# A wait on the up matmuls of the shared units ahead of each of POOL's last dispatches

## What was changed

Before each dispatch, POOL computes at build time a count n from batch and rank, and where n is positive it waits until `SH["up_mm"]` has reached it, that is, until n shared units have had their up matmuls.

```diff
         B1 = 11
         S_UNROLL = 5
         POOL_LAG = 11
+        PACED = 10
         AFTER_COUNT = 5
...
             def scatter_to(k):
                 def part(b, u):
 
+                    n = (b - PACED) * TOPK + k - 2
+                    if n > 0:
+                        pool.wait_ge(SH["up_mm"], min(n, 2 * B1))
                     if u == 0:
                         pool.wait_ge(S["slot_ready"], b + 4)
                         pool.wait_ge(S["weights_set"], b + 4)
```

## The program it belongs to

```python
x = x + xattn(layernorm(x), ctx)               # 16 batches, [128 x 256] each
xt = layernorm(x).reshape(2048, 256)
scores = softmax(xt @ Wg.T)                    # 16 experts in 4 groups
topi = top 4 experts of the best 2 groups; weights = scores[topi]
h = silu(xt @ W1[e].T) * (xt @ W3[e].T)        # 176 hidden, experts e = 0..15
y = sum over the 4 chosen experts of weight * (h @ W2[e].T)
z = silu(xt @ Ws1.T) * (xt @ Ws3.T) @ Ws2.T    # shared part, 352 hidden
out = x + y + z
```

## The kernel as it stood

| | |
|---|---|
| timed runs | 464.65, 466.83, 470.1 us, median 466.83 us |
| profiled execution | 459.79 us, of which span of the instructions 457.8 us |
| granted TensorE clock, mean | 0.818 |
| busy share of the span | PE 73%, PEld 50%, DVE 60%, ACT 46%, POOL 51% |
| dispatches of line 1351 | 64, 65.4 us busy, 1021 ns mean |

### One profiled run, no edit

The page is one execution under the profiler, slowest core; times in us unless marked ns, Lnnn a source line. Parts: engine busy times, 40 slices in busy tenths (PEclk is TensorE's granted clock), DMA queues, the critical chain, the costliest instruction groups (busy, mean ns, idle before and its releaser), DMA issues.

```text
span 457.8 us, 9903 instructions
## 1 busy us (share of the span) xinstructions
PE 332.7 (73%) x2379; PEld 229.9 (50%) x2380; DVE 275.3 (60%) x976; ACT 210.1 (46%) x553; POOL 235.2 (51%) x284
## 2 busy tenths in 40 slices
PE   0788897977888732575099797988988798897830
PEld 0565575655566521243066465665656566574510
DVE  4488879867886883552044454555545455563686
ACT  2466765555454422331145354555555445564510
POOL 2567765588888888717500054554554445453000
PEclk9998766566555555887589999999999989999975
DMA  8713123133333342317340155555555545512994
GB/s 291 246 57 102 64 62 103 56 120 106 119 106 106 115 150 108 116 67 257 124 84 0 32 125 134 126 128 114 125 131 123 118 114 131 129 42 61 348 349 161
DMA packets 82055, 57.79 MB, mean 126 GB/s; under 512 B 58858, under 2 KB 75501, under 8 KB 82032
## 3 DMA queue, kind: packets, MB, share of 16 engines
q1 hardware_dynamic: 63600, 39.60, 30.6%
q0 software_dynamic: 6912, 17.84, 11.0%
q10 hardware_dynamic: 11520, 0.09, 1.5%
HBM read 24.58 MB, written 24.53 MB: 107 GB/s over the span
## 4 chain that ended last, share of the span: by engine, by line
PE 44%; POOL 17%; DVE 12%; issue 12%; another core or an unknown queue 5%; DMA 5%; ACT 2%; SPq 1%; DVEq 0%; POOLq 0%; ACTq 0%
PE bank L715 18%; PE bank L730 12%; POOL slot_rows L1351 6%; DVE x_all L1278 4%; PE bank L723 3%; POOL v L1331 3%; DMA x_all<-x_dram 3%; POOL r L1333 2%; PE bank L721 2%; DMA w<-ranked 2%; PE bank L597 2%; POOL x_all L1313 2%; PE bank L642 1%; PE bank L623 1%
## 5 line engine op out<-in xcount | busy, mean ns | idle before, releaser
L1378 POOL DMA_INDIRECT ranked<-ctx_all x80 | 79.1, 989 | 114.5 <-ACT ctx_all L576 75.4
L730 PE MATMUL bank<-w,hT 128*128 (+3 forms) x560 | 82.3, 280 | 11.2 <-DVE hT L1263 5.8
L715 PE MATMUL bank<-w,ctx_all 128*128 x480 | 85.5, 315 | 1.6 <-issue 1.3
L1351 POOL DMA_INDIRECT slot_rows<-rows_all,slot_k x64 | 65.4, 1021 | 25.6 <-issue 16.7
L1145 DVE SCALAR_TENSOR_TENSOR hid<-bank,silu 128x176 f32<-128x176 f32 x112 | 38.2, 341 | 67.1 <-ACT silu L528 42.9
L528 ACT ACTIVATE silu<-bank 128x176 f32<-128x176 f32 x112 | 35.4, 316 | 75.5 <-PE bank L715 32.2
L730 PEld LDWEIGHTS bank<-w,hT 128*128 128x128 f16 (+1 forms) x560 | 52.5, 100 | 29.9 <-issue 16.5
L533 ACT ACTIVATE hh<-hid 128x176 f16<-128x176 f32 x112 | 39.0, 348 | 39.4 <-DVE hid L1145 31.2
L721 PE MATMUL bank<-hal,hh 128*128 128x128 f16 x112 | 25.2, 225 | 41.5 <-DVE hh L1150 22.5
L715 PEld LDWEIGHTS bank<-w,ctx_all 128*128 128x128 f16 x480 | 43.0, 98 | 20.8 <-issue 3.4
L1263 DVE COPY hT<-bank 128x384 f16<-128x384 f16 x80 | 28.6, 357 | 36.7 <-PE bank L723 22.1
(11 more groups left out here) (139 smaller groups left out, 607.4 us busy)
## 6 DMA issues: line engine op xcount, KB each, us to landing
wst<-w_dram SPq DMA_DIRECT2D x18, 608.0 KB
w<-ranked SPq DMA_DIRECT2D x16, 512.0 KB, 8.8
slot_rows<-pad_rows SPq DMA_DIRECT2D x17, 144.0 KB
x_all<-x_dram SPq DMA_DIRECT2D x4, 512.0 KB, 7.9
out_dram<-x_all SPq DMA_DIRECT2D x4, 512.0 KB, 4.2
ctx_all<-ctx_dram SPq DMA_DIRECT2D x1, 1536.0 KB, 10.7
ctx_all<-slot_rows SPq DMA_TRANSPOSE x80
ctx_all<-slot_rows ACTq DMA_DIRECT2D x80, 1.0 KB
```

Source lines behind the costliest of these rows:

```text
L715: i = mm(U[j][:, 0:UP1], xt(2 * part + k), w[:, span(wcol + wpart * WH + k * UP1, UP1)], start=k == 0 and (wpart, part) == (0, 0), stop=k ...
L730: i = mm(y[:, 0:T], hT[0:rows, j, k * P:(k + 1) * P], w[0:rows, span(col, T)], start=start and n == 0, stop=stop and n == len(parts) - 1)
L1351: G.indirect_dma_start(scatter_rows, bass.IndirectOffsetOnAxis(ap=slot_k[:, b * TOPK + k:b * TOPK + k + 1], axis=0), rows32[:, b * ROW32:( ...
L1378: G.indirect_dma_start(ranked, bass.IndirectOffsetOnAxis(ap=pair(m)[1], axis=0), y_sb[:, m % YR, :], None, bounds_check=(TOPK + 1) * TOKEN ...
```

## Measured

The kernel now needs 4.0% less time.

Four timed runs of the changed kernel give a median of 446.06 us (444.69 to 448.04) against 466.78 us (464.65 to 470.1) of the kernel before: a ratio of 0.9604, 95% interval 0.9557 to 0.9651 (the medians divide to 0.956, its lower end). The forecast was 447.6 us. The profiled execution took 445.92 us with a span of 443.8 us, clock 0.813 in the mean, against 459.79, 457.8 and 0.818.

What follows compares the result with a forecast made beforehand. It took bursts of POOL dispatches, one per 1.26 us, delaying reports to be the bound. Gains of 2.5 and 17.5 less 0.8 make 19.2 us: 466.83 - 19.2 = 447.6 us, range 439 to 461.

Steps and rivals of the forecast that it cites:

- What bounds the kernel: Stage S: indirect dispatches from POOL, one per 1.26 us kept up for about ten, make reports of finished work late.
- First burst, 2.5 us: Dispatches from 181.18 to 196.16 us: two now wait, burst ends earlier, unit 3's silu 2.5 us sooner; bounds 0 and 6.5.
- The clock, for which nothing was counted: First burst: PE's clock may stay up over a shorter hole; no gain was counted for it.
- Second burst, 17.5 us: Units 8 to 11, one dispatch per unit: 6.3 us instead of 23.8, gain 17.5 us.
- The lower bound: Second burst: if each of three units pays the 3.27 us stall beside padding blocks, only 7.7 us are gained.
- Units 5 to 8, and 11 to 20: Units 5 to 8 keep their spacing, 2.5 us earlier; units 11 to 20 lose 0.8 us to dispatches beside them.
- The handover, 6.0 us under 6.55: From unit 20's end to tile 0: dispatch and load take 6.0 us, 6.55 available; nothing lost, at most 1 us.
- The sum, 19.2 us: Whole kernel: 2.5 + 17.5 - 0.8 = 19.2 us gained, profiled execution from 459.79 to 440.6.
- the argument from stage E: Stage E dispatches 1.96 us apart in the mean, 1.61 inside a run, PE 87% busy: 1.6 us or slower is harmless.
- Another cause: Rival on both holes: something other than the bursts makes them; 467 us, no change; chance 0.08.
- The padding does not let go: Rival on the second burst: several dispatches still go beside faster padding blocks; gain 9.4, 457.4 us; chance 0.14.
- Dispatch and report hold each other up: Rival from unit 5 to 20: each unit pays in turn, a loss above 1.4 us per unit; 495 us; chance 0.10.

Runs made afterwards that it cites:

- experiment 4: Kernel before, no waits, one small power operation (0.57 us) on POOL ahead of each dispatch of batches 9 to 15: 444.07 us, ratio 0.9562.
- experiment 5: Kernel before plus 16 extra back-to-back indirect dispatches after 12 units, 128 bytes for each of 128 rows, to a tensor nobody reads: 492.32 us.
- 6: Kernel before plus 16 extra back-to-back indirect dispatches after 12 units, whole rows of 1152 bytes, to a tensor nobody reads: 491.80 us.
- experiment 1: Kernel before, with SP writing its padding blocks only after all 64 dispatches have landed: 463.88 us, ratio 0.9987.
- experiment 7: Kernel before plus 16 extra plain DMAs, without index, from POOL's queue after 12 units, each 128 pieces of 128 bytes: 465.92 us.
- experiment 10: Changed kernel plus the 0.57 us spacer operation ahead of the dispatches of batches 9 to 11: 452.4 us, ratio 0.9737.
- experiment 3: Changed kernel keeping only the first five waits, those of batches 10 and 11: 461.94 us, ratio 0.9945 (0.9894 to 0.9997).
- experiment 8: Kernel before, no waits, one short scale-and-add ahead of each of the last 28 dispatches, one per 1.52 us: 441.26 us, ratio 0.957.
- experiment 12: Changed kernel with every wait asking for one unit more, the last for unit 21: 445.55 us.

## Afterwards

### Why the prediction was right

*What bounds the kernel.* Right, and now shown from three sides: the holes go when the dispatches are spread with no other change (experiment 4), a new hole comes where a new burst is put (5 and 6), and the padding (1), the bytes (6) and transfers on POOL's queue as such (7) are out. What the prediction had too long is "kept up for about ten": in experiment 5 a report is late after three dispatches, in experiment 10 beside four.

*First burst, 2.5 us.* Right in size: unit 5 starts at 200.00 (forecast 199.4; 201.90 before), 1.9 us earlier in this execution, and the five waits alone give 2.4 us between medians, with the wide interval of experiment 3. The 2.5 is a middle value between bounds of 0 and 6.5, so its size is no test of the mechanism. The burst that is left still makes unit 3 late by 3.1 us. The clock, for which nothing was counted, gave nothing: over 181 to 197 us it is 0.61 in the mean, 0.82 before, and up matmuls of a unit take up to 1.97 us there at its lower level, 1.06 at the upper.

*Second burst, 17.5 us.* Right, at the upper value: unit 8 to unit 11 takes 5.5 us (forecast 6.3, before 23.8), a gain of 18.3. The sixteen waits alone give 15.5 us between medians. The lower bound put a stall of 3.27 us down to the padding; in experiment 1, with no padding beside, a stall of 2.54 us stands at the same place in the burst, before the transposes at 215.34.

*Units 5 to 8, and 11 to 20.* Units 5 to 8 were to keep their spacing; they take 8.5 us instead of 7.7: TensorE is idle for 0.86 and 1.97 us before the transposes of units 4 and 6, 0.28 and 1.56 before. The 0.8 us loss of units 11 to 20 did not come: 15.86 us with a dispatch beside each, 15.88 before. The window over units 10 to 20 shows PE 98% busy at full clock:

```profile
212.00:232.00 20.00, 19.55 (x158) 13.00 (x157) 10.49 (x40) 11.92 (x35) 11.11 (x12) 1.00 0.31 108
```

*The handover, 6.0 us under 6.55.* It was hidden, but it measures 6.54 us, and the half microsecond of margin is gone. Unit 20 ends at 230.91 and tile 0 starts 6.54 us later, as before, but the chain of waits (start, length, what) now runs through it:

```profile
231.19 2.46 DMA slot_rows<-rows_all,slot_k
...
233.72 0.31 SPq L354
...
234.18 2.75 DMA ctx_all<-slot_rows
236.93 0.52 issue
```

The load took the 2.75 us that were estimated at 2.7. From unit 20's end to the load's issue it was 3.27 us, 3.29 in the sum; the 0.52 us at the end had no term. Still the handover costs nothing: in experiment 8, whose last dispatch was done 4.8 us before unit 20's matmuls ended, tile 0 follows unit 20 by 6.55 us too. Its earlier tile 0, 235.59, comes from an earlier unit 20. Work and load now end together, so that any later last dispatch shows, as in experiment 12.

*The sum, 19.2 us.* Tile 0 moved 19.46 us. That this is so near is in part luck: the first burst and units 5 to 8 gave 0.6 and 0.7 us less than forecast, the second burst and units 11 to 20 0.8 us more each. The medians of the timed runs differ by 20.7 us, the ratio gives 18.5 (16.3 to 20.7), the profiled execution moved 13.9: stage E took 5.4 us more in it. That is where the argument from stage E was too strong. The prediction called one dispatch per 1.6 us harmless there; it went by a mean and by one gap of 1.61 us, where the same trace has gaps down to 1.29 us and one late report, and it had one execution, the shortest stage E of the study. In the others, experiments 5 and 6 aside, silu waits for late reports two to nine times from 236 us on, mostly some 2 us each. Of the eight in experiment 10, seven stand behind dispatches 1.41 and 1.51 us apart, as POOL's timeline shows for the one at 302.85:

```profile
298.58 0.98 POOL L1386 DMA_INDIRECT ranked<-ctx_all  x1 [2.91 <-ACT ctx_all L578]
299.98 0.98 POOL L1386 DMA_INDIRECT ranked<-ctx_all  x1 [0.42 <-issue]
301.49 0.98 POOL L1386 DMA_INDIRECT ranked<-ctx_all  x1 [0.52 <-issue]
```

That is in line with the 0.7 to 2.4 us at 1.52 in experiment 8, but such gaps stand elsewhere too with no report late, and no run spreads the dispatches of stage E, so their part in it is argued and not shown. That the change itself lengthens stage E is not shown: kernels without paced dispatches have up to 162.2 us (experiment 7). What decides how many turns of its loop are hit was not settled.

*The rivals.* "Another cause" falls with experiment 4. Its support was the Trainium skill's page "SBUF — State Buffer", section "Who interferes with whom", by which a DMA never contends with a compute engine. Experiment 7 agrees with that for plain DMAs, at 465.92 us; experiment 5, at 492.32 us, is a case that the section does not cover, where the dispatches of DMAs cost PE its time though nobody reads what they write. "The padding does not let go" falls with the 18.3 us, and experiment 1 has the hole without the padding. "Dispatch and report hold each other up" needed 1.4 us per unit, and units 11 to 20 lost nothing. The tie has another weakness, which no rival named: it paces only while the units are behind (experiment 10).

*What stays open.* Why the indirect form delays the reports of other engines. Experiment 7 leaves it to the index or to what POOL does in its 0.96 us; no run here takes these apart. It is not PE's reports alone: in the first burst of the kernel before, VectorE's rest term of unit 2 is done at 192.71, but TensorE's transposes of it start 3.3 us later (timelines of DVE and of PE).

```profile
192.42 0.29 DVE L1150 TENSOR_TENSOR hh<-hid,hh 128x128 f16<-128x128 f32 x1 [0.42 <-issue]
```

```profile
196.00 0.29 PE L721 MATMUL bank<-hal,hh 128*128 128x128 f16 x1 [4.42 <-remote]
```

### What to carry to other kernels

When the chain of waits shows long stretches of "another core or an unknown queue" and engines wait "remote" for work that has ended, look for a burst of indirect dispatches on POOL in the same stretch, even if POOL looks idle enough and DMA is a quarter busy. Some 0.6 us of other work between two dispatches is enough here and needs no wait, while 0.2 us left delays of up to 2.4 us; a wait on another engine's progress does it too, but only while that engine is behind, and it puts the last dispatch on the path. An argument that a rate is harmless should rest on several executions, not on one.

### What the runs showed of the hardware

- An indirect dispatch of 128 rows holds POOL 0.96 us and follows the last after 1.26 us, for rows of 128 bytes as of 1152; a plain DMA of 128 pieces of 128 bytes holds POOL 0.54 us.
- Twelve to sixteen of the former back to back made reports of PE 5 to 18 us late, and one of VectorE 3.3 us; sixteen of the latter made none late by over 0.04 us. At one indirect dispatch per 1.52 us the delays were 0.7 to 2.4 us, at 1.77 and 1.83 us at most 0.04.
- Spacing the dispatches by idle work and pacing them by waits gave the same time, as far as the intervals tell: 0.9562 (0.9476 to 0.9649) at 1.83 us and 0.957 (0.9489 to 0.965) at 1.52 us, against 0.9604 (0.9557 to 0.9651) of the change.
